# Two top-p threshold searches in a two-layer graph network: a start from sampled mean and variance, and interpolation of logarithms

**Trace summary.** One profiled execution on the slowest core, in us unless ns is written; L12 is line 12 of the kernel. 1 busy time (PEld: TensorE's weight loads), 2 busy tenths in 40 slices (PEclk: granted clock), 3 DMA queues, 4 the chain that ended last, 5 costly groups with the idle time before them and its releaser, 6 DMA issues.

```text
span 1062.7 us, 10689 instructions
## 1 busy us (share of the span) xinstructions
PE 856.5 (81%) x3912; PEld 686.3 (65%) x3912; DVE 687.7 (65%) x1237; ACT 307.0 (29%) x441; POOL 136.6 (13%) x155
## 2 busy tenths in 40 slices
PE   3867999999489999769959877466476858999997
PEld 2645888776378887647738655354365646887875
DVE  6466988988788861366788985989986353442010
ACT  5554332231122221346476800101112323331000
POOL 2300000000000000000000012225456660000000
PEclk9877999999799999679979998688778989999999
DMA  8805544532011111354645542101102516434764
GB/s 288 272 9 186 212 173 192 216 144 97 25 68 41 41 60 40 134 194 159 189 170 203 220 162 90 46 1 31 50 31 59 172 41 208 151 91 152 262 239 154
DMA packets 63786, 140.08 MB, mean 132 GB/s; under 512 B 6496, under 2 KB 31300, under 8 KB 59492
## 3 DMA queue, kind: packets, MB, share of 16 engines
q1 hardware_dynamic: 63716, 139.26, 37.8%
HBM read 92.43 MB, written 46.80 MB: 131 GB/s over the span
## 4 chain that ended last, share of the span: by engine, by line
PE 44%; DVE 34%; ACT 8%; DMA 5%; issue 4%; POOL 3%; DVEq 1%; SPq 0%; ACTq 0%; POOLq 0%
PE ACC L1572 24%; PE BIG L1690 5%; DVE X L1138 5%; DVE cand L1212 4%; DVE X L1220 4%; PE ACC L1590 3%; PE ACC L1484 3%; ACT X L862 2%; PE BIG L1553 2%; DVE X L1233 2%; PE BIG L1541 2%; DMA E<-in_adj_dram 2%; DVE state L1056 2%; DVE PAN L1071 2%; DVE cum L1236 2%
## 5 line engine op out<-in xcount | busy, mean ns | idle before, releaser
L1572 PE MATMUL ACC<-XA,PAN 128*128 128x512 f32 (+3 forms) x1452 | 351.0, 400 | 0.2 <-POOL XA L635 0.2
L1572 PEld LDWEIGHTS ACC<-XA,PAN 128*128 128x128 f32 (+3 forms) x1452 | 274.2, 190 | 67.7 <-issue 0.9
L1572 PE MATMUL ACC<-XB,PAN 128*128 128x512 f32 (+3 forms) x726 | 177.5, 406 | 5.0 <-DVE STG L1375 3.9
L1572 PEld LDWEIGHTS ACC<-XB,PAN 128*128 128x128 f32 (+3 forms) x726 | 139.4, 194 | 39.5 <-issue 4.5
L1138 DVE SCALAR_TENSOR_TENSOR X<-E,state 128x1354 bf16<-128x1354 f32 (+1 forms) x104 | 163.8, 1624 | 0.2
L618 POOL TENSOR_TENSOR E<-E,X 128x1354 f32<-128x1354 f32 (+1 forms) x11 | 40.7, 3704 | 635.6 <-DVE state L1277 635.6
L862 ACT ACTIVATE X<-E,state 128x1354 bf16<-128x1354 f32 (+1 forms) x56 | 79.1, 1415 | 15.8 <-DVE state L1192 15.8
L1530 PE MATMUL BIG<-flag 128*1 128x1 f32 x44 | 4.1, 163 | 80.0 <-DVE PAN L1071 69.7
L1690 PE MATMUL BIG<-PAN,TR 128*128 128x512 f32 (+1 forms) x264 | 63.9, 404 | 3.9 <-ACT E L752 3.3
L1553 PE MATMUL BIG<-ident_r,E 128*128 128x128 f32 (+3 forms) x363 | 56.7, 317 | 11.4 <-DVE E L1274 7.9
L1071 DVE TENSOR_TENSOR PAN<-BIG,PAN 128x1408 fp32r<-128x1408 f32 x33 | 53.4, 1619 | 15.3 <-ACT PAN L791 14.9
(11 more groups left out here) (176 smaller groups left out, 995.5 us busy)
## 6 DMA issues: line engine op xcount, KB each, us to landing
PAN<-panels_d SPq DMA_DIRECT2D x22, 1408.0 KB, 6.3
panels_d<-PAN SPq DMA_DIRECT2D x11, 1408.0 KB, 5.7
AR<-in_adj_dram SPq DMA_DIRECT2D x10, 677.0 KB, 6.5
E<-in_adj_dram SPq DMA_DIRECT2D x10, 677.0 KB
E<-in_adj_dram SPq DMA_DIRECT2D x10, 640.0 KB
ht_d<-XB SPq DMA_DIRECT2D x22, 256.0 KB, 3.6
XB<-ht_d SPq DMA_DIRECT2D x11, 512.0 KB, 4.5
xat_d<-TR SPq DMA_DIRECT2D x11, 512.0 KB, 2.6
```

The lines of the kernel that those rows point to most:

```text
L1572: last = nc.tensor.matmul(acc[0:R, :], pan(slot, ph)[0:c, k * P:k * P + R], nat(rhs, rh, k), start=(m == 0), stop=(m == n - 1))
```

**Old kernel.**

| what | before |
|---|---|
| median of 3 runs | 1069.17 us (1065.45 to 1069.26) |
| the profiled execution | 1064.51 us, span 1062.7 us |
| busy, share of the span | PE 81%, PEld 65%, DVE 65%, ACT 29%, POOL 13% |
| chain of waits | PE 44%, DVE 34%, ACT 8%, DMA 5%, issue 4%, POOL 3% |
| an evaluation on DVE (L1138) | 104 times, mean 1624 ns |
| the two functions of an evaluation on ACT (L862) | 56 times, mean 1415 ns |
| maximum of a tile of logits (L1056) | 22 times, mean 1566 ns |
| the two passes of a round of eight (L1212, L1220) | 33 times each, mean 1572 and 1561 ns |
| statistics over 512 columns (L1378) | 11 times, mean 694 ns |

**Task.**

```python
def adj_from_feats(Xa, W1, W2, W3):                  # P_TOP = 0.9
    logits = (Xa @ W1) @ W2 @ (Xa @ W3).T
    order = argsort(-logits, axis=1)
    vals = take_along_axis(logits, order, axis=1)
    csum = cumsum(softmax(vals, axis=1), axis=1)
    k_i = sum(csum < P_TOP, axis=1) + 1              # how many of a row are kept
    masked = logits where its rank in the row is below k_i, else -inf
    return softmax(masked, axis=1)

def layer0(X, S, ...):
    R = (S + eye) / rowsum(S + eye)
    Xf, Xa, Z = X, X, 0
    for s in range(2):
        A = adj_from_feats(Xa, W1, W2, W3)
        Xf, Xa = R @ Xf, A @ Xa
        Z = Z + Xf @ U1[s] + Xa @ U2[s]
    return layernorm(X + Z) * gamma + beta

def layer1(x, A):
    B = (A + A.T) * 0.5 + eye
    d = rowsum(B) ** -0.5
    return A @ (d[:, None] * B * d[None, :]) @ x

h = relu(layernorm(x));  x = x + layer0(h, adj, ...)
h = relu(layernorm(x));  x = x + layer1(h, adj)
```

**Modification.** Both searches begin at a first threshold worked out from the row's mean and variance over the first 256 logits, and later tries interpolate linearly between logarithms of the threshold and of the mass beyond it (the bits of a float read as an integer stand for its logarithm). The first search has 3 rounds in place of 5, and the last 3 tiles of each are evaluated on ScalarE; the second has 6 in place of 7. `rg1_step` stands after every third of VectorE's evaluations, and the first tiles are chosen between the last such steps. In layer 1 twice the identity is added to the panel by VectorE and no longer by two matmuls a tile. The diff, cut to its core:

```diff
-HALVINGS = (3, 3)
-ACT_TILES = 4
+ACT_TILES = (3, 4)
 AHEAD = 2
-AIMS = ((3.0, 3.0), (4.4, 2.7, 4.1, 3.1))
+AIMS = ((2.0, 3.0), (3.0, 3.0, 3.0, 4.0, 4.0))
+SAMPLE = 256
+LN2 = 0.6931471805599453
+OCTAVE = 2.0 ** 23
+BIAS = 127 * OCTAVE
+SLOPE = 0.7
+MARGIN = 0.2 * OCTAVE
...
+            def spread_roots(s):
+                act.wait_ge(spread_in, s + 1)
+                nc.scalar.activation(spreads, spreads, ACT.Sqrt).then_inc(spread_out, 1)
...
+            scratched = [0]
+            def act_evaluate(i):
+                R = rows(i)
+                for f, out_ in ((ACT.Relu, m_try), (ACT.Sign, sign_sum)):
+                    scratched[0] += 1
+                    if scratched[0] > 2:
+                        act.wait_ge(act_scratched, scratched[0] - 2)
+                    o = (scratched[0] % 2) * N
+                    last = nc.scalar.activation(X[0:R, N + 8:2 * N + 8].bitcast(BF16)[:, o:o + N], Et(i), f,
+                                                bias=minus_try[0:R, i:i + 1], accum_out=out_[0:R, i:i + 1])
+                    last.then_inc(act_scratched, 1)
+            def act_round_end():
+                act.wait_ge(act_scratched, scratched[0])
+                nc.scalar.copy(act_scratch, act_scratch).then_inc(act_evaluated, 1)
+            def early_evaluate(r, k, summed):
+                act.wait_ge(try_made, r + 1)
+                act.wait_ge(row_summed, summed)
+                act_evaluate(NT - ACT_TILES[0] + k)
+                if k == ACT_TILES[0] - 1:
+                    act_round_end()
...
+            before_out = {1: ((0, 2),), 3: ((1, 1),), 5: ((2, 1),)}
+            after_g = {0: ((0, 0), (0, 1)), 2: ((1, 0),), 3: ((1, 2),), 4: ((2, 0),), 5: ((2, 2),)}
             row_sum(0)
             panel_high_part(0)
+            spread_roots(0)
             for i in range(NT):
                 if i + 1 < NT:
                     row_sum(i + 1)
                     panel_high_part(i + 1)
                 if i >= 1:
                     t_high_part(NT + i - 1)
+                for r, k in before_out.get(i, ()):
+                    early_evaluate(r, k, min(i + 2, NT))
                 act.wait_ge(rR_made, i + 1)
                 product_out(i, rR)
                 if i >= 1:
                     g_high_part(i - 1)
+                for r, k in after_g.get(i, ()):
+                    early_evaluate(r, k, min(i + 2, NT))
...
+            spread_roots(1)
...
-            scratched = [0]
-            share = NT - ACT_TILES
-            for r in range(HALVINGS[1] + len(AIMS[1])):
-                act.wait_ge(try_made, r + 1)
+            share = NT - ACT_TILES[1]
+            for r in range(1 + len(AIMS[1])):
+                act.wait_ge(try_made, 1 + len(AIMS[0]) + r + 1)
                 v_due = [i for i in range(NT) if r * share <= v_after[i] < (r + 1) * share]
-                for k in range(ACT_TILES):
+                for k in range(ACT_TILES[1]):
                     if k < len(v_due):
                         v_high_part(v_due[k])
-                    act_evaluate(NT - ACT_TILES + k)
-                for i in v_due[ACT_TILES:]:
+                    act_evaluate(NT - ACT_TILES[1] + k)
+                for i in v_due[ACT_TILES[1]:]:
                     v_high_part(i)
-                act.wait_ge(act_scratched, scratched[0])
-                nc.scalar.copy(act_scratch, act_scratch).then_inc(act_evaluated, 1)
+                act_round_end()
...
             def row_max(s, i):
                 dve.wait_ge(logits_made, NT * s + i + 1)
                 R = rows(i)
+                bn = (y_bn, x1_bn)[i % 2][0:R, :]
+                link(nc.vector.bn_stats(bn, BIG[i % 2][0:R, 0:SAMPLE]))
+                nc.vector.bn_aggr(mean_var[0:R, 2 * i:2 * i + 2], bn)
                 nc.vector.tensor_reduce(nmax[0:R, i:i + 1], BIG[i % 2][0:R, 0:N], AX.X, ALU.max,
                                         negate=True).then_inc(max_made, 1)
...
+            def start_search(s):
+                dve.wait_ge(exp_made, NT * (s + 1))
+                dve.wait_ge(max_made, NT * (s + 1))
+                mv = mean_var.rearrange("p (t c) -> p c t", c=2)
+                mean, var = mv[:, 0, :], mv[:, 1, :]
+                link(nc.vector.tensor_tensor(x_try, mean, nmax, ALU.add))
+                link(nc.vector.tensor_scalar(tail, S.bitcast(I32), LN2 / OCTAVE,
+                                             math.log((1 - TOP_P) / N) - 127 * LN2, ALU.mult, ALU.add))
+                link(nc.vector.scalar_tensor_tensor(out=m_try, in0=var, scalar=0.5, in1=x_try, op0=ALU.mult, op1=ALU.add))
+                link(nc.vector.tensor_tensor(tail, tail, m_try, ALU.subtract))
+                link(nc.vector.tensor_scalar(tail, tail, -2.0, 1.2, ALU.mult, ALU.max))
+                nc.vector.tensor_copy(m_hi, var)
+                nc.vector.tensor_tensor(m_lo, tail, var, ALU.mult).then_inc(spread_in, 1)
+                link(nc.vector.tensor_tensor(x_try, x_try, var, ALU.add))
+                nc.vector.tensor_scalar(T, S, TOP_P, None, ALU.mult)
+                link(nc.vector.tensor_scalar(beyond, S, 1 - TOP_P, None, ALU.mult))
+                link(nc.vector.tensor_scalar(t_try, S, FLOOR, None, ALU.mult))
+                nc.vector.tensor_copy(lo, t_try.bitcast(I32))
+                nc.vector.memset(hi, CEILING)
+                link(nc.vector.tensor_copy(tail, beyond.bitcast(I32)))
+                dve.wait_ge(spread_out, s + 1)
+                link(nc.vector.scalar_tensor_tensor(out=x_try, in0=m_lo, scalar=-1.116, in1=x_try, op0=ALU.mult, op1=ALU.add))
+                link(nc.vector.scalar_tensor_tensor(out=x_try, in0=m_hi, scalar=1.113, in1=x_try, op0=ALU.mult, op1=ALU.add))
+                link(nc.vector.tensor_scalar(x_try, x_try, OCTAVE / LN2, BIAS - 0.043 * OCTAVE, ALU.mult, ALU.add))
+                link(nc.vector.scalar_tensor_tensor(out=x_try, in0=lo, scalar=MARGIN, in1=x_try, op0=ALU.add, op1=ALU.max))
+                link(nc.vector.tensor_scalar(x_try, x_try, CEILING - MARGIN, None, ALU.min))
+                link(nc.vector.tensor_tensor(m_lo, x_try, lo, ALU.subtract))
+                nc.vector.scalar_tensor_tensor(out=m_lo, in0=m_lo, scalar=-SLOPE, in1=tail, op0=ALU.mult, op1=ALU.add)
+                link(nc.vector.tensor_scalar(m_hi, x_try, -SLOPE, SLOPE * CEILING, ALU.mult, ALU.add))
+                link(nc.vector.tensor_tensor(m_hi, m_hi, tail, ALU.add))
             def narrow():
                 dve.wait_ge(dve_own, own[0])
-                link(nc.vector.tensor_tensor(up, m_try, T, ALU.is_ge))
-                link(nc.vector.tensor_tensor(down, m_try, T, ALU.is_lt))
-                nc.vector.copy_predicated(lo, up, t_try)
-                nc.vector.copy_predicated(m_lo, up, m_try)
-                nc.vector.copy_predicated(hi, down, t_try)
-                link(nc.vector.copy_predicated(m_hi, down, m_try))
-            def halve():
-                link(nc.vector.tensor_scalar(t_try.bitcast(I32), hi.bitcast(I32), 0.5, None, ALU.mult))
-                link(nc.vector.scalar_tensor_tensor(out=t_try.bitcast(I32), in0=lo.bitcast(I32), scalar=0.5,
-                                                    in1=t_try.bitcast(I32), op0=ALU.mult, op1=ALU.add))
+                link(nc.vector.tensor_tensor(tail, S, m_try, ALU.subtract))
+                nc.vector.tensor_tensor(up, m_try, T, ALU.is_ge)
+                nc.vector.tensor_tensor(down, m_try, T, ALU.is_lt)
+                link(nc.vector.tensor_copy(tail, tail.bitcast(I32)))
+                nc.vector.copy_predicated(lo, up, x_try)
+                nc.vector.copy_predicated(m_lo, up, tail)
+                nc.vector.copy_predicated(hi, down, x_try)
+                link(nc.vector.copy_predicated(m_hi, down, tail))
             def interpolate(aim):
-                link(nc.vector.scalar_tensor_tensor(out=t_try, in0=hi, scalar=-aim, in1=T, op0=ALU.mult, op1=ALU.add))
-                nc.vector.tensor_tensor(m_try, m_lo, m_hi, ALU.subtract)
-                link(nc.vector.tensor_tensor(t_try, t_try, m_hi, ALU.subtract))
+                link(nc.vector.scalar_tensor_tensor(out=tail, in0=t_try, scalar=aim, in1=beyond, op0=ALU.mult, op1=ALU.add))
+                nc.vector.tensor_copy(x_try, tail.bitcast(I32))
+                link(nc.vector.scalar_tensor_tensor(out=m_try, in0=m_hi, scalar=64.0, in1=m_lo, op0=ALU.add,
+                                                    op1=ALU.subtract))
+                nc.vector.tensor_tensor(x_try, x_try, m_lo, ALU.subtract)
                 link(nc.vector.reciprocal(m_try, m_try))
-                link(nc.vector.tensor_tensor(t_try, t_try, m_try, ALU.mult))
-                nc.vector.tensor_tensor(m_try, lo, hi, ALU.subtract)
-                link(nc.vector.tensor_scalar(t_try, t_try, CLIP, 1 - CLIP, ALU.max, ALU.min))
-                link(nc.vector.tensor_tensor(t_try, t_try, m_try, ALU.mult))
-                link(nc.vector.tensor_tensor(t_try, t_try, hi, ALU.add))
```

(100 more changed lines are left out.)

**After the run.** Slower: a run takes 3.6% more time than it did.

| | before | after |
|---|---|---|
| median | 1067.95 us (4 runs) | 1107.80 us (4 runs, 1103.4 to 1108.7) |
| ratio after / before | | 1.0365, 95% interval 1.0338 to 1.0392 |
| span of the profiled execution | 1062.7 us | 1105.3 us |
| busy: PE, DVE, ACT | 856.5, 687.7, 307.0 us | 861.7, 660.5, 324.4 us |
| evaluations on DVE | 104 | 66 |

A forecast was written before the change was run, and what follows sets the result against it. It took TensorE as nearly full beside the first search, so VectorE's evaluations cost time only where TensorE idles. Terms: -24 + 4 + 6 - 15 + 26 - 5 = -8 us, so 1061 us, range 1042 to 1079.

The forecast's parts named there:

- the gain of 24 us: End of first search, 220 to 340 us: TensorE's 20.6 us idle time and the slow clock come back, -24 us.
- the rows that are still short: Strongest way to slower: coarser searches trigger extra rounds, about 9 us a tile; three such tiles would end at 1088 us.
- the three waits for flags: Second search: one more graph step falls behind it; VectorE waits about 10, 18 and 8 us for flags, +26 us.
- opening of the first search: First search: VectorE's longer opening delays the second panel, +4 us.
- statistics in two stages of logits: Sampling statistics add some 0.5 us per pair of tiles to the maximum, exponential and logits chain, +3 us in each stage.
- one round of the second search less: Second search: a round takes 14.8 us, so one fewer gives -15 us.
- identity products gone: Last adjacency stage: dropping the identity products saves 0.47 to 0.62 us a tile, -5 us.
- ScalarE's 18 added passes should fit its slack: ScalarE's 18 added passes, about 1.4 us each, were expected to fit its slack, with no term in the sum.

**Why the prediction was wrong.**

The forecast was 8 us less: gains of 24 us at the end of the first search, 15 for a round of the second and 5 for the identity products, against losses of 36. The kernel took 40 us more. The largest loss was foreseen; the step that failed is the gain of 24 us that should have outweighed it, of which 8.6 came back, and beside it the rows that are still short, which had no part in the sum and cost 15.1.

**The main cause of the loss** is that the shorter second search pushed one graph step out of its list. The steps' places are counted in evaluations (25, 30, 35, 40, 45). With 49 evaluations five steps lay inside the search, with 42 only four. VectorE and TensorE carry out their lists in order, so from there on the joined flag of each tile stood behind graph products that waited for late steps, and VectorE waited 10.7, 19.2 and 11.2 us for flags; with a fourth of 0.4 that is 41.5 us behind the second search, against 10.1 before. From the end of the search to the choosing of the seventh tile the kernel lost 32.4 us. With the steps after every 4th evaluation and nothing else changed, the kernel took 1081.7 us in place of 1107.8. With a whole round added back it took 1092.4, faster with more work. That queues of VectorE and ScalarE are strictly first in, first out is what the Trainium skill says too (PSUM — Partial Sum Buffer, section "Engine vs sequencer instructions"). This trace agrees with it, by the 19.2 us in which a `choose`, whose passes take nothing from that flag, stood behind its reading.

**This step of the prediction was right.** It said that one more graph step would fall behind the search and named the three waits for flags as about 10, 18 and 8 us, +26; they were 10.7, 19.2 and 11.2, +31. Where it failed was in the other terms of the sum, which should have outweighed it:

| term | predicted, us | measured in the two traces, us |
|---|---|---|
| TensorE's idle time and slow clock at the end of the first search come back | -24 | -8.6 |
| opening of the first search | +4 | +8.6 |
| statistics in two stages of logits | +6 | +4.5 and +4.2 |
| attention stage to second logits, and products with U2 | 0 | -1.7 and +3.6 |
| one round of the second search less | -15 | -13.6 |
| flag waits and what hangs on them | +26 | +32.4 |
| extra rounds for a short row | 0 | +15.1 |
| identity products gone | -5 | -2.0 |
| sum | -8 | +42.6 |

The +3.6 us in the stage with the products with U2 had no term in the sum; it was 2.3 to 3.6 us in all six kernels with the change, and its cause is open.

**The first search was worth nothing.** The prediction took all of TensorE's idle time from 220 to 340 us, 20.6 us, and the slow clock with it (0.79 granted from 260 to 300), for what a shorter search returns. 11.7 us of idle time stayed, at a clock of 0.96. Between the same two events, the last adjacency product and the first projection, idle time fell from 17.1 to 9.4 us: a wait of 4.7 us for the first weight tile and one of 4.7 for a flag are gone, but the wait for the second weight tile grew from 3.2 to 4.7. This tile still follows a `choose` that stands behind a graph step, and this step waits for ScalarE: in the timelines of VectorE and TensorE of the changed kernel,

```profile
279.02 0.69 DVE L1129 TENSOR_TENSOR XB<-ACC,XB 128x512 fp32r<-128x512 f32 x1 [9.59 <-ACT XB L838]
...
292.16 2.61 PE L1618 MATMUL BIG<-ident_r,E 128*128 128x128 f32 x11 [4.70 <-DVE E L1337]
```

VectorE had 9.6 us free, and the choosing of the third tile stood behind. That it could have filled them is read from the kernel's waits alone; putting it ahead was not tried. So 8.6 us came back, and the opening had lost as many.

**"ScalarE's 18 added passes should fit its slack" failed.** Slack over a stage is not slack at each place of the list. Four passes ahead of one row sum held up VectorE, and through it TensorE by 3.9 us, after which 12 matmuls took 5.5 us in place of 2.9 at a granted clock of 0.82. With the passes moved behind the row sum the wait was 0.8 us; by the traces that is worth 2 to 4 us (the kernel took 1103.0 us, an interval that overlaps with the change's). From the first panel to the last adjacency product that kernel took 4.3 us more than the one before, so the +4 us that the prediction had for VectorE's longer opening were about right, and the rest goes with ScalarE's passes; it varies, as with the passes where the change has them two other kernels took 6.3 and 6.6 us more, and not 8.6. The table that ScalarE loads for the square root in the opening cost nothing by its load: it took 1.28 us and was over 3.2 us before the operand from VectorE came. The Trainium skill gives 1283 ns for a load and about as much again for a drain (ScalarE: Activation LUTs, section "What ACT_TABLE_LOAD costs"); the first figure agrees with the trace, and the second does not show as time of its own on this path.

**The short row was named as a risk and priced too low.** A tile with a row that is still short behind its `choose` takes a branch with two more rounds of eight. The prediction gave this no part in the sum and 9 us a tile. One tile of the second search took the branch. Between reading its flag and its reciprocal lay 14.4 us where other tiles need 1.3, and with the tile behind it the lag grew by 15.1. With the extra rounds left out the kernel took 1088.9 us, 15.3 us less by the spans of the two traces. The price was 4 us short: the four passes were 6.3 us of the 13.1, and the rest went into small operations, the drains between them and 3.7 us in which the counts are read and the branches decided. With one round more in the search the same tile took the branch again, so the missing round alone is not what makes a row short; what does was not tried.

**What was right in kind and off in size:** a round saved 13.6 us (15 predicted), the graph products of the last adjacency stage follow each other at 8.73 us in place of 9.19 (0.46 each, about as predicted), and the statistics cost 4.5 and 4.2 us in place of 3 each. The 4.5 us varies: in the six kernels with the change the first panel was turned between 2.2 and 4.5 us later than before. And the -2.0 us of the identity products is within the spread of the traces: from `choose(1, 8)` to the end these six took 305.5 to 313.0 us with the same code, and the kernel before 307.5.

**The sum closes.** With the graph steps earlier, the extra rounds left out and ScalarE's passes moved, the kernel took 1065.7 us, 1.0000 of the kernel before (0.9981 to 1.0019). The three causes are the loss. What 38 evaluations fewer on VectorE could have gained is not there even then: the first search lies beside TensorE's products, and behind the second VectorE still waits 22.0 us for flags and products, 12.7 before.

**What to carry to other kernels.**

Where steps for another engine are placed by a count of some other work, cutting that work moves them: before you cut, list which steps fall out at the end, who waits for them and what stands behind that wait, as this cost more (32 us) than the cut saved (14 us). An engine's idle time in a window (20.6 us here) is not what a change elsewhere returns (8.6 us); read for each gap which instruction ends it and whether that one is really let go earlier. A branch that no tile took before needs a price from its full path, drains and decisions included, as soon as a change makes its input less exact.

**What the runs showed of the hardware that was not expected.**

- In the branch, 3.7 us passed between the last operation on VectorE and the next, with no wait on another engine that the profile shows, while the program reads four counts into registers and takes four decisions; in the kernel with a round more it was 4.1 us. An ordinary reading of one flag and its decision cost 1.2 us in the same timeline.
- A wait of 3.9 us on TensorE in the opening cost 2.6 us more behind it, as 12 matmuls took 5.46 us in place of 2.88. Across the kernels the same 12 took longer the longer TensorE had waited just before them: 3.0 us behind a wait of 0.8 us, 4.57 and 4.58 behind 2.5 and 2.7, 5.46 behind 3.9.
